# A state-space block with a ternary feed-forward: the projection stage with another evacuation, another split of engines and twelve row slots

**Profile.** How to read it: one execution, slowest core, us unless ns; L and a number is a source line. 1 busy time by engine, 2 the same in 40 slices (tenths; PEclk the granted TensorE clock), 3 DMA queues, 4 the chain that set the end, 5 groups by cost and what they waited for, 6 DMA issues and landing times. The chain is left out here.

```text
span 1329.6 us, 20527 instructions
## 1 busy us (share of the span) xinstructions
PE 1246.5 (94%) x6277; PEld 1040.4 (78%) x6277; DVE 1232.8 (93%) x2049; ACT 930.0 (70%) x1516; POOL 521.1 (39%) x520
## 2 busy tenths in 40 slices
PE   4899999999999999999999999999999999847776
PEld 3688888888888888888888888888888888646776
DVE  6888999999999999999999999999999999879998
ACT  6667777777777777777777777777777766545775
POOL 1223343334334433344333433343344323424676
PEclk8999999999999999999999999999999999978999
DMA  5111111111111110111111111111110000135786
GB/s 174 33 32 40 42 48 47 47 47 47 47 47 47 43 36 32 47 47 47 47 35 44 47 47 47 47 47 47 47 47 25 24 32 33 47 145 174 240 272 204
DMA packets 63071, 88.23 MB, mean 66 GB/s; under 512 B 2880, under 2 KB 54080, under 8 KB 63040
## 3 DMA queue, kind: packets, MB, share of 16 engines
q1 hardware_dynamic: 63040, 87.84, 19.8%
HBM read 54.15 MB, written 33.69 MB: 66 GB/s over the span
## 5 line engine op out<-in xcount | busy, mean ns | idle before, releaser
L1142 POOL TENSOR_TENSOR h_lo<-temps,h_hi 128x512 fp32r<-128x512 f32 x128 | 216.4, 1702 | 259.9 <-ACT h_hi L568 259.9
L1150 POOL TENSOR_TENSOR z_lo<-z_buf,z_hi 128x512 fp32r<-128x512 f32 x64 | 82.7, 1293 | 238.2 <-ACT z_hi L632 238.2
L838 DVE TENSOR_TENSOR_SCAN temps<-temps 128x512 f32<-128x512 f32 x128 | 166.0, 1297 | 0.1
L858 DVE TENSOR_TENSOR_SCAN temps<-temps 128x512 f32<-128x512 f32 x128 | 155.9, 1218 | 0.0
L554 ACT ACTIVATE temps<-temps 128x512 f32<-128x512 f32 x128 | 76.9, 626 | 56.9 <-DVE temps L813 56.8
L333 PE MATMUL hidden_banks<-xs_hi,dl_hi 128*128 128x512 f32 x256 | 105.0, 410 | 10.0 <-DVE xs_lo L906 7.2
L1128 POOL TENSOR_SCALAR x_tmp<-x_mv 128x4 f32<-128x4 f32 x32 | 27.4, 856 | 207.0 <-DVE x_mv L946 207.0
L560 ACT ACTIVATE temps<-temps 128x512 f32<-128x512 f32 x128 | 80.7, 630 | 39.0 <-DVE temps L838 36.2
L568 ACT ACTIVATE h_hi<-temps 128x512 fp32r<-128x512 f32 x128 | 77.0, 625 | 36.2 <-DVE temps L858 36.2
L402 PE MATMUL misc_banks<-h_hi,C_hi 128*128 128x512 f32 x256 | 101.3, 396 | 0.9 <-POOL h_lo L1142 0.9
L333 PE MATMUL hidden_banks<-xs_hi,A_hi 128*128 128x512 f32 x256 | 102.1, 399 | 0.0
(11 more groups left out here) (163 smaller groups left out, 3838.1 us busy)
## 6 DMA issues: line engine op xcount, KB each, us to landing
x_scratch<-x SPq DMA_DIRECT2D x32, 516.0 KB, 2.7
x_in<-x SPq DMA_DIRECT2D x32, 512.0 KB, 3.5
x_res<-x SPq DMA_DIRECT2D x32, 512.0 KB, 3.5
temps<-x_scratch SPq DMA_DIRECT2D x16, 516.0 KB, 4.7
x<-x_scratch SPq DMA_DIRECT2D x8, 516.0 KB, 4.6
out<-xn SPq DMA_DIRECT2D x8, 512.0 KB, 3.3
out<-x_res SPq DMA_DIRECT2D x8, 512.0 KB, 3.3
out<-x1n SPq DMA_DIRECT2D x8, 512.0 KB, 3.2
```

The source lines that it names most:

```text
L838: dve.tensor_tensor_scan(out=cumul[:, j % 2, :], data0=delta[:, j % 2, :], data1=delta[:, j % 2, :], initial=0.0, op0=ALU.add, op1=ALU.byp ...
L858: dve.tensor_tensor_scan(out=hsum[:, j % 2, :], data0=gated[:, j % 2, :], data1=gated[:, j % 2, :], initial=0.0, op0=ALU.add, op1=ALU.bypa ...
L1142: pool.tensor_tensor(h_lo[:, r, j, :], hsum[:, j % 2, :], h_hi[:, r, j, :].bitcast(F32), ALU.subtract).then_inc(g_hlo, 1)
L1150: pool.tensor_tensor(z_lo[:, m, :], z_buf[:, m, :], z_hi[:, m, :].bitcast(F32), ALU.subtract).then_inc(g_zlo, 1)
```

**Timings so far.**

| what | value |
|---|---|
| time, three runs | 1321.83, 1337.17, 1338.90 us |
| median | 1337.17 us |
| span of the profiled execution (its own time is not listed apart from it) | 1329.6 us |
| PE busy | 1246.5 us, 94% of the span |
| DVE busy | 1232.8 us, 93% |
| ACT busy | 930.0 us, 70% |
| POOL busy | 521.1 us, 39% |
| `gamma` is known (the reciprocal of it starts) | at 1185.33 us |
| first and last 20 us of full projection batches: PE, DVE, ACT, POOL busy, 1240 to 1260 | 16.16, 19.99, 14.59, 11.80 us |
| the same, 1300 to 1320 | 15.92, 20.00, 14.94, 16.53 us |

**Computes.**

```python
def block_1(x):                       # x: [32, 512, 256]; called with layernorm(x)
    x = silu(depthwise_conv3(lin(x, w1)) + conv_b)
    x_delta = softplus(lin(x, dl_w, dl_b))
    A_bar = exp(-x_delta * lin(x, A_w, A_b))
    A_cum = cumprod(A_bar, axis=1)
    h = cumsum(lin(x, B_w, B_b) * A_cum, axis=1)
    ssm_out = lin(h, C_w, C_b) + lin(x, D_w, D_b)
    return ssm_out + lin(ssm_out * silu(lin(ssm_out, w2)), w3)

def block_2(x):
    xn = (x - mu) * rsqrt(var + 1e-3) * ln_gamma + ln_beta
    beta = mean(abs(weight))
    w_q = clip(round(weight / (beta + 1e-5)), -1, 1)
    gamma = max(abs(xn))                            # over the whole tensor
    xq = clip(xn * 128 / gamma, -128 + 1e-5, 128 - 1e-5)
    return einsum('bsd,du->bsu', xq, w_q) * (gamma * beta / 128)

x = x + block_1(layernorm(x))
x = x + block_2(layernorm(x))
```

**Modification.** The evacuation after the transposes no longer holds `128 / gamma`: it applies `ln_gamma` and `ln_beta` alone, the clip goes against `±CLIP * gamma / 128`, and the factor of the result is `beta` alone. So evacuations can run before `gamma` is known: batches 0 to 4 are normalised and transposed, and 0 to 3 evacuated, inside the last steps of the first stage. VectorE evacuates (all batches but 2 and 3), ScalarE normalises all four tiles of a batch. Rows are loaded into twelve slots, the result is written over the row in its slot, and it is stored from there. Slots 6 and 7 take the last two batches straight from `x1` in SBUF; they are not written to the scratch tensor and not loaded again. The loops of the stage are unrolled, and each engine has a new order of its pieces.

```diff
@@ -138,16 +141,25 @@
         raw_ffn = s_buf
...
+        R1 = 12
+        KEPT = 6
+        def batch_at(s):
+            return s if s < KEPT else B - 2 + s - KEPT if s < KEPT + 2 else s - 2
+        def rows(flat):
+            return flat.rearrange("p (t d) -> p t d", t=TT)
+        x1_extra = sb("x1_extra", [P, TT * XW])
+        x1_in = [rows(x1_extra[:, :]), rows(xn_row[:, :])]
+        x1_in += [rows(temps[:, k * TT * XW:(k + 1) * TT * XW]) for k in range(4)]
+        x1_in += [x1[:, 0, :, :], x1[:, 1, :, :], rows(x_res_row[:, :])]
+        x1_in += [rows(runs[:, k * TT * XW:(k + 1) * TT * XW]) for k in range(2)] + [rows(x1n_row[:, :])]
         xn2 = x_in
-        xc = [z_buf, gate, s_buf, xs]
+        xc = [xs, temps[:, 4 * TT * XW:].rearrange("p (r l) -> p r l", r=CD), z_buf, gate, s_buf]
+        NV = len(xc)
         q_hi, q_lo = xs_hi, xs_lo
-        y_out = [xn[:, :, :], x_res[:, :, :], x1n[:, :, :],
-                 runs[:, TT * XW:TT * XW + TT * D].rearrange("p (t d) -> p t d", t=TT)]
         hb = ctx.enter_context(nc.psum_tensor("hidden_banks", [P, 6, L], F32))
@@ -228,16 +240,24 @@
                 between()
             step(B + 3, 1)
...
+        EVAC_ON_ACT = (2, 3)
+        def wait_evacuated(eng, s, c):
+            if s < 0:
+                return
+            if s in EVAC_ON_ACT:
+                eng.wait_ge(q_evac_a, CD * (s - EVAC_ON_ACT[0]) + c + 1)
+            else:
+                eng.wait_ge(q_evac_v, CD * (s if s < EVAC_ON_ACT[0] else s - len(EVAC_ON_ACT)) + c + 1)
+        def wait_loaded(eng, s):
+            if not KEPT <= s < KEPT + 2:
+                eng.wait_ge(d_x1[s % R1], 16 * (s // R1 + 1) if s % R1 not in (KEPT, KEPT + 1) else 16 * (s // R1))
+        def outside(s):
+            return not 0 <= s < B
         block = ctx.enter_context(nc.Block())
@@ -265,8 +285,21 @@
                 wait(sp, v_x1, 2 * n)
                 sp.dma_start(x_res[:, :, :], x_v[bass.ds(n, 1)].rearrange("o p t d -> (o p) t d")).then_inc(d_res, 16)
+            def load_x1(s):
+                n, r = batch_at(s), s % R1
+                if s >= R1:
+                    sp.wait_ge(d_out[r], 16 * (s // R1))
+                sp.wait_ge(d_store[n % 2], nth(n, n % 2, 2))
+                sp.dma_start(x1_in[r].rearrange("p t d -> p (t d)"),
+                             scratch[bass.ds(n, 1)].rearrange("o p f -> (o p) f")).then_inc(d_x1[r], 16)
+            def store(s):
+                n, r = batch_at(s), s % R1
+                sp.wait_ge(q_fin, 2 * s + 2)
+                sp.dma_start(out_v[bass.ds(n, 1)].rearrange("o p t d -> (o p) t d"), x1_in[r][:, :, 0:D]).then_inc(d_out[r], 16)
             def store_x1(n, r):
-                if absent(n):
+                if absent(n) or (isinstance(n, int) and n >= B - 2):
                     return
                 sp.wait_ge(g_x1stat, n + 1)
                 sp.dma_start(scratch[bass.ds(n, 1)].rearrange("o p f -> (o p) f"),
@@ -286,38 +319,28 @@
                     step(2 * i + u, u)
             for t in range(B - 4, B + 2):
                 step(t, t % 2)
...
+                if last(t):
+                    load_x1(0)
+                    sp.wait_ge(p_xT, CD * B)
+                    load_x1(1)
             sp.wait_ge(g_hlo, HD * B)
             sp.wait_ge(a_hhi, HD * B)
...
+            for s in range(2, KEPT):
+                load_x1(s)
+            sp.wait_ge(v_x1, 2 * B)
+            load_x1(8)
             sp.wait_ge(v_reduced, 2)
...
+            load_x1(9)
+            load_x1(10)
+            sp.wait_ge(q_T, CD * (KEPT + 2))
+            load_x1(11)
+            for s in range(B):
+                store(s)
+                if s >= 1 and s + R1 - 1 < B:
+                    load_x1(s + R1 - 1)
+            for r in range(R1):
+                sp.wait_ge(d_out[r], 16 * len(range(r, B, R1)))
         @block.tensor
@@ -460,6 +483,10 @@
                 state_product(t - 2, u, 1)
                 hidden_product(t - 1, 1 - u, 3, DL)
                 hidden_product(t - 1, 1 - u, 2, A)
+                if last(t - 2):
+                    pe.wait_ge(v_gated, HD * B)
+                    transposes(0)
+                    transposes(1)
                 gate_product(t - 2, 0)
                 gate_product(t - 2, 1)
                 hidden_product(t - 1, 1 - u, 1, B_)
@@ -478,54 +505,50 @@
                 pe.wait_ge(v_init, 1)
                 pe.matmul(hb[:, 5, 0:1], ones[:, :], scal[:, 0:1], start=True, stop=True).then_inc(p_small, 1)
...
+            def y_bank(s, half):
+                return hb[:, 4 + half, :] if s % 2 == 0 else mb[:, half, :]
+            def transposes(s):
+                if outside(s):
+                    return
+                src = x1n if s == KEPT + 1 else xn2[:, s % 2, :, :]
+                if s == KEPT + 1:
+                    pe.wait_ge(a_x1n_last, TT)
+                else:
+                    pe.wait_ge(q_norm, s + 1 if s < KEPT + 1 else s)
                 for c in range(CD):
+                    wait_evacuated(pe, s - 2, c)
                     for i in range(TT):
-                        done = pe.transpose(hb[:, 2 * r + c, i * P:(i + 1) * P], xn2[:, r, i, c * P:(c + 1) * P], ident[:, :])
+                        done = pe.transpose(hb[:, 2 * (s % 2) + c, i * P:(i + 1) * P], src[:, i, c * P:(c + 1) * P], ident[:, :])
                     done.then_inc(q_T, 1)
...
+            def projection(s):
+                if outside(s):
+                    return
+                pe.wait_ge(q_lo_s, CD * s + CD)
+                wait(pe, q_fin, 2 * (s - 1))
                 for i in range(TT):
-                    acc = y_bank(r, i // 2)[:, (i % 2) * D:(i % 2 + 1) * D]
+                    acc = y_bank(s, i // 2)[:, (i % 2) * D:(i % 2 + 1) * D]
                     tok = slice(i * P, (i + 1) * P)
                     for k in range(CD):
-                        pe.matmul(acc, q_hi[:, r, k, tok], wq[:, k, :], start=(k == 0), stop=False)
-                        done = pe.matmul(acc, q_lo[:, r, k, tok], wq[:, k, :], start=False, stop=(k == CD - 1))
+                        pe.matmul(acc, q_hi[:, s % 2, k, tok], wq[:, k, :], start=(k == 0), stop=False)
+                        done = pe.matmul(acc, q_lo[:, s % 2, k, tok], wq[:, k, :], start=False, stop=(k == CD - 1))
                     if i % 2 == 1:
                         done.then_inc(q_y, 1)
-            pe.wait_ge(v_gated, HD * B)
-            for n in range(2):
-                transposes(n, n)
+            run_steps(step, pe)
+            transposes(2)
+            transposes(3)
             pe.wait_ge(v_chain, 1)
             pe.transpose(hb[0:1, 4, 0:P], scal[:, 1:2], ident[:, :]).then_inc(p_small, 1)
             pe.wait_ge(v_chain, 2)
             pe.matmul(hb[:, 5, 0:1], ones[0:1, :], scal[0:1, 2:3], start=True, stop=True).then_inc(p_small, 1)
...
+            transposes(4)
+            pe.wait_ge(v_chain, 4)
+            for s in range(B + 1):
+                transposes(s + 5)
+                projection(s - 1)
         @block.scalar
@@ -644,6 +667,36 @@
                         done.then_inc(a_x1n_last, 1)
                 if not last(n):
                     done.then_inc(a_x1n, 1)
+            def normalise(s):
+                if outside(s) or s == KEPT + 1:
+                    return
+                wait_loaded(act, s)
+                wait(act, q_T, CD * (s - 1))
+                src = x1_in[s % R1]
+                for i in range(TT):
+                    done = act.activation(xn2[:, s % 2, i, :], src[:, i, 0:D], ACT.Identity, scale=src[:, i, D:D + 1],
+                                          bias=src[:, i, D + 1:D + 2])
+                done.then_inc(q_norm, 1)
+            def evacuate(s):
+                for c in range(CD):
+                    act.wait_ge(q_T, CD * s + c + 1)
+                    act.wait_ge(v_z, CD * B)
+                    if s == 2:
+                        act.wait_ge(g_zlo, CD * B)
+                    act.activation(xc[s % NV][:, c, :], hb[:, 2 * (s % 2) + c, :], ACT.Identity, scale=col("ln_gamma", c),
+                                   bias=col("ln_beta", c)).then_inc(q_evac_a, 1)
+            def split_hi(s):
+                if outside(s):
+                    return
+                wait(act, q_y, 2 * (s - 1))
+                for c in range(CD):
+                    act.wait_ge(q_clip, CD * s + c + 1)
+                    act.activation(q_hi[:, s % 2, c, :], xc[s % NV][:, c, :], ACT.Copy).then_inc(q_hi_s, 1)
             normalise_x(0, 0)
             split_hi_of("dl")
@@ -662,6 +715,9 @@
                 ssm_out(t - 2, 0, True)
                 ssm_out(t - 2, 0, False)
                 normalise_x(t + 1, 1 - u)
+                if last(t - 1):
+                    normalise(0)
+                    normalise(1)
                 decay(t - 1, 0)
                 exp_u(t - 1, 2)
                 ssm_out(t - 2, 1, False)
@@ -697,48 +753,17 @@
                 normalise_x1(t - 3, 1 - u)
                 decay(t - 1, 3)
```

(158 more changed lines are left out.)

**Effect.** The kernel now needs 6.1% more time.

The changed kernel takes 1411.06 us (median of 4 runs, 1410.14 to 1412.66) against 1331.15 us for the kernel before in 4 runs of its own (1321.83 to 1338.90). The ratio is 1.0612, 95% interval 1.0539 to 1.0686: slower by 80 us. The profiled execution of the changed kernel took 1411.73 us, and its span is 1409.5 us, against a span of 1329.6 us before.

What follows compares the result with a forecast made beforehand. ScalarE and TensorE taking turns, 6.3 us per batch, were to bound the projection stage: some 42 us longer gives 1380 us, a clock averaging 0.8 adds 18 us; likeliest 1396 us, range 1366 to 1436 us.

Steps and rivals of the forecast that it cites:

- The chain of waits: Projection stage: ScalarE and TensorE take turns once per batch, 6.3 us against 3.86 us before.
- How many batches pay: Projection stage: some 24 batches go through the full cycle of ScalarE and TensorE, 151 us in all.
- The clock: TensorE's part of each cycle: at an average clock of 0.8, 3.0 us becomes 3.75 us, the stage 18 us longer.
- the likeliest case: Whole kernel: 1396 us, with the projection stage some 42 us longer and 18 us more for a clock averaging 0.8.
- The stage and the time: Stage after gamma: 183 to 190 us against 144.3 us, some 42 us longer, giving 1380 us before any clock loss.
- the start of the stage: Projection stage: the first two batches and the wait for the first projection add about 10 us.
- Work moved into the drain: End of the first stage: costs ScalarE and VectorE a few us, and gives back about as much at gamma.
- The way to the other side: Projection stage: turns overlap more, VectorE's load of about 3.5 us per batch sets the pace, 1312 us; faster 0.05.

**Why the prediction was right, and where it fell short.**

The main cause of the slowdown is a chain of waits that makes ScalarE and TensorE take turns in the projection stage. ScalarE splits a batch only after a projection that TensorE has put behind the transposes of a later batch. Those transposes wait for the normalisation that ScalarE has put behind its previous split. With these two pieces swapped on TensorE, and nothing else, the changed kernel went from 1411.1 to 1303.9 us; with the two pieces swapped on ScalarE instead it took 1306.0 us. Both are faster than the kernel before (ratios 0.982 and 0.983 to its median of 1326.4 us in seven further runs, each interval below 1). All else that the change does, taken together, was worth a gain of 1.8% (1.1% to 2.5%), and the order of the pieces turned it into a loss of 6.1%.

**The chain of waits, which the prediction named: right.** It saw that ScalarE's split waits for a projection that stands behind transposes that wait for ScalarE, and added the pieces up to 6.3 us at full clock. With TensorE kept at full clock the turn was 6.19 us: split 1.06, normalisation with its semaphore 2.11, transposes 0.85, projection to release 2.17.

**How many batches pay: right.** The prediction said 24. The trace shows ScalarE waiting 24 times for the projection, 4.8 us each, between 1200 and 1400 us, and 24 full turns between its splits at 1195.54 and 1386.57 us.

**The clock: named, and too mild.** The prediction took an average of 0.8 in the likeliest case, and 18 us for it. The granted clock was 0.73 from 1180 to 1400 us, and filling TensorE's idle time with useless products brought 42.5 us back. The turn took 7.98 us on average (23 turns from 1203.05 to 1386.57 us), 1.8 us more than the filled one. In the slowest batches the whole TensorE part ran at the lower level, 1.2 GHz: transposes 1.62 and projection 3.80 us, against 0.85 and 2.17 us at 2.4 GHz. This is the term that was sized too small, by 24.5 us.

**The stage and the time.** The prediction put the stage behind gamma at 183 to 190 us at full clock. With the clock kept up by the useless products, the stage took 188.0 us (1366.6 - 1178.57), in that range: 16.4 us up to the first full turn, 148.6 us for 24 turns, 23.0 us for the rest, where the prediction had about 10, 151 and 22. With the real clock the stage took 230.1 us: 16.1, 191.0 and 22.9 us. That is 85.8 us more than the 144.3 us of before, of which 5.9 us came back because gamma was known earlier (1179.44 against 1185.33 us): 79.9 us in the spans, and 79.9 us between the medians.

The forecast of 1396 us meant a loss of 59 us, on a time before of 1337 us (its terms, 1337 + 42 + 18, give 1397). The loss was 80 us. The turns with their clock were 22 us longer than forecast and the start of the stage 6 us. That the time itself missed by 15 us only is in part luck: the kernel before came out at 1331 us with a fourth run, and gamma was known 5.9 us earlier, and neither was foreseen.

**Work moved into the drain: no net cost seen.** The prediction gave it a few us, and as much back at gamma. Ahead of gamma ScalarE now also normalises batches 0 to 4 and evacuates two of them, and VectorE evacuates two (1.52 us each). Gamma was not later for it but 5.9 us earlier. Little of that is the drain's: the last `x1` addition of the first stage already stood at 1167.7 us against 1173.0 us, and already at 1000 us VectorE had begun 1578 instructions against 1567, in a loop whose arithmetic the change leaves alone. Why it was ahead is open; the kernel before varies by 17 us between its own runs, and no run here was made for this.

**The way to the other side.** The prediction said that, if the turns overlapped, VectorE would set the pace with 3.5 us per batch and the time would be 1312 us. With the turns broken VectorE does set the pace, without a gap, at 3.68 us per batch, and the time was 1303.9 us. The mechanism is right and the price of a batch 0.2 us low; the stage took 124.4 us, and it began 7 us earlier than in the kernel before (gamma at 1178.34 us). The 1312 us stood 25 us below the time before that the prediction used; measured was 22.5 us below the median of seven further runs of the kernel before (1326.4 us), so the 8 us between 1312 and 1303.9 lie in the time before and not in the gain.

The gain of the other parts goes with the first ten batches. The prediction took 3.86 us per batch for the kernel before, which holds from about 1260 us on; the first ten took 5.2 us each (additions from 1197.77 to 1250.13 us). In that part the same three normalisations on VectorE took 1.05 us in one batch and 3.10 us in the next. VectorE's timeline of the kernel before, with one of GpSimd's lines and two of the later additions (3.86 to 3.87 us apart):

```profile
1227.20 1.05 DVE L1020 TENSOR_SCALAR x_in<-temps 128x256 f32<-128x256 f32 x3
...
1230.43 3.10 DVE L1020 TENSOR_SCALAR x_in<-temps 128x256 f32<-128x256 f32 x3
1230.47 2.59 POOL L1169 TENSOR_TENSOR xs_lo<-z_buf,xs_hi 128x512 fp32r<-128x512 f32 x2 [5.65 <-ACT xs_hi L727]
1233.46 2.94 DVE L1067 TENSOR_SCALAR s_buf<-s_buf 128x512 f32<-128x512 f32 x2
...
1287.90 1.40 DVE L1077 SCALAR_TENSOR_TENSOR xn<-hidden_banks,scal,x_extra 128x512 f32<-128x512 f32 x2
...
1291.77 1.40 DVE L1077 SCALAR_TENSOR_TENSOR x_res<-misc_banks,scal,x 128x512 f32<-128x512 f32 x2
```

The change takes these instructions off VectorE, and with the turns broken a batch takes 3.68 us nearly from the start: ten batches at 5.24 - 3.68 us and 22 at 3.86 - 3.68 us come to 19.6 us, by estimate, of the 19.9 us by which the stage got shorter (144.3 - 124.4). No run made this part of the change alone, so how much of it is the normalisations' is not shown. That the long ones waited for GpSimd fits: the short normalisations at 1227.20 us fell into GpSimd's pause of 5.65 us, the long ones at 1230.43 us began with its work. The clip of the changed kernel has two sizes as well: 1.89 us for a pair while GpSimd worked (1205.16 us in the kernel after) and 0.99 to 1.01 us, with the pieces swapped, for the pairs that began in the last 0.3 us of GpSimd's work and ran in its pause. No run took GpSimd's work away, so this is argued and not shown. The Trainium skill, page "SBUF — State Buffer", section "SBUF: two separate sides", says that VectorE in a two-port mode and GpSimd exclude each other from a shared pair of ports for a whole instruction. By that rule the trace agrees, as far as the two sizes go; in which mode VectorE ran, no view here shows.

**What to carry to other kernels.**

When two engines run unrolled loops in program order, write down for each piece what it waits for and what stands ahead of that on the other engine, over the distance of one iteration: no engine busy above two thirds (here 13.0 of 20 us at most), with long waits of two engines that point at each other, is the sign of such turns. Before moving work between engines to even out the load, check that no piece waits, through the other engine, for the piece that its own engine issues just before it, and put the piece that the other engine waits for first. If TensorE must idle in a regular rhythm, price its part both ways: an average clock of 0.8 gave 18 us here, the whole part at the lower level would be about 58 us by estimate (24 batches, 5.42 against 3.02 us), and 42.5 us were measured.

**What the runs showed of the hardware.**

The clock did not stay up in a rhythm of 3.2 us idle and 4.3 to 5.4 us of TensorE's part. In the changed kernel TensorE's products of 256 columns began 0.21 us apart after each such pause. In some batches they came down to about 0.115 us on the way through the projection: from 1201.55 us on in a batch whose transposes began at 1198.71 us, and not at all in the next, whose transposes began at 1206.22 us and whose projection ended at 1211.6 us. TensorE's timeline of the changed kernel:

```profile
1201.33 0.41 PE L534 MATMUL hidden_banks<-wq,xs_hi 128*128 128x256 f32 x1
1201.55 0.32 PE L535 MATMUL hidden_banks<-wq,xs_lo 128*128 128x256 f32 x1
1201.70 0.28 PE L534 MATMUL hidden_banks<-wq,xs_hi 128*128 128x256 f32 x1
1201.82 0.28 PE L535 MATMUL hidden_banks<-wq,xs_lo 128*128 128x256 f32 x1
```

These are the two levels, 1.2 and 2.4 GHz, and the turns differ by them: about 7.5, 7.8 and 8.6 us in a repeating pattern, with the granted clock at 0.68 to 0.75 in every stretch of 20 us from 1200 to 1380 us. With the pauses filled by useless products the clock was 1.00 in every stretch from 1200 to 1280 us, and every turn took 6.19 or 6.20 us. The kernel before had 11.46 us of TensorE work from 1220 to 1240 us with a clock of 0.91; the changed kernel had 11.01 us in the same stretch with 0.72. So the busy share did not tell the clock here. The Trainium skill, page "TensorE: Matmul & The Clock Gate", section "What's actually happening", states that "the default state is throttled, and activity releases the throttle". By that rule added work can save time, and the run with 12 added products per batch agrees, with 42.5 us saved.
